# An eight-core recommendation tower: load release, warm-up products and two fills moved

**Profiler page.** How to read it: one execution, slowest core, us unless ns; L and a number is a source line. 1 busy time by engine, 2 the same in 40 slices (tenths; PEclk the granted TensorE clock), 3 DMA queues, 4 the chain that set the end, 5 groups by cost and what they waited for, 6 DMA issues and landing times.

```text
span 174.2 us, 2698 instructions; the slowest of 8 cores (171.5 to 174.2 us)
## 1 busy us (share of the span) xinstructions
PE 163.4 (94%) x1041; PEld 147.6 (85%) x1041; DVE 117.9 (68%) x155; ACT 99.0 (57%) x123; POOL 26.9 (15%) x21
## 2 busy tenths in 40 slices
PE   6738999999998999999999999979999999999983
PEld 5536999998886889999998888879999988888982
DVE  3204599696667774876464999867793469998831
ACT  2214583956834656455547978573524298777620
POOL 2400038800300303532422100000000000000000
PEclk9987999999999999999999999999999999999999
DMA  5959899999999996463639699999998556898000
GB/s 115 254 141 246 240 329 329 317 316 339 313 275 313 334 299 236 135 229 124 188 98 316 145 300 324 277 340 366 331 328 311 182 193 177 244 267 311 20 0 0
DMA packets 12867, 41.81 MB, mean 240 GB/s; under 512 B 2591, under 2 KB 2719, under 8 KB 12854
## 3 DMA queue, kind: packets, MB, share of 16 engines
q1 hardware_dynamic: 10550, 37.44, 66.9%
q0 software_dynamic: 2304, 4.20, 9.7%
HBM read 45.82 MB, written 0.00 MB: 263 GB/s over the span
## 4 chain that ended last, share of the span: by engine, by line
PE 75%; DMA 11%; DVE 6%; ACT 3%; issue 3%; DVEq 0%; POOLq 0%; ACTq 0%
PE acc_ps L385 13%; PE acc_ps L387 13%; PE acc_ps L386 13%; PE acc_ps L458 9%; PE acc_ps L460 9%; PE acc_ps L459 9%; DMA wraw<-units 6%; PE fill_ps L353 6%; DVE wsp L662 4%; DMA rows<-tables,lists 4%; ACT wsp L476 2%; PE acc_ps L364 1%; DMA num_sb<-numbers 1%; ACT pair L509 1%; PE acc_ps L359 1%
## 5 line engine op out<-in xcount | busy, mean ns | idle before, releaser
L662 DVE TENSOR_TENSOR wsp<-wraw,wsp 128x1024 fp32r<-128x1024 f32 x69 | 82.8, 1222 | 32.3 <-ACT wsp L476 29.0
L476 ACT ACTIVATE wsp<-wraw 128x1024 fp32r<-128x1024 f32 x69 | 72.1, 1060 | 36.7 <-PE acc_ps L387 18.5
L385 PE MATMUL acc_ps<-X,wsp 128*128 128x256 f32 x192 | 55.2, 288 | 0.6 <-DVE X L679 0.6
L387 PE MATMUL acc_ps<-X,wsp 128*128 128x256 f32 x192 | 54.4, 283 | 0.0
L386 PE MATMUL acc_ps<-X,wsp 128*128 128x256 f32 x192 | 54.3, 283 | 0.0
L458 PE MATMUL acc_ps<-wsp,X 128*128 128x512 f32 (+1 forms) x114 | 43.4, 380 | 0.0
L460 PE MATMUL acc_ps<-wsp,X 128*128 128x512 f32 (+1 forms) x114 | 42.5, 373 | 0.0
L459 PE MATMUL acc_ps<-wsp,X 128*128 128x512 f32 (+1 forms) x114 | 42.5, 373 | 0.0
L385 PEld LDWEIGHTS acc_ps<-X,wsp 128*128 128x128 f32 x192 | 36.8, 192 | 1.0 <-issue 1.0
L386 PEld LDWEIGHTS acc_ps<-X,wsp 128*128 128x128 f32 x192 | 36.8, 192 | 0.1
L387 PEld LDWEIGHTS acc_ps<-X,wsp 128*128 128x128 f32 x192 | 36.8, 191 | 0.0
(11 more groups left out here) (72 smaller groups left out, 63.6 us busy)
## 6 DMA issues: line engine op xcount, KB each, us to landing
wraw<-units SPq DMA_DIRECT2D x69, 512.0 KB, 9.0
late<-late_bias SPq DMA_DIRECT2D x1, 640.0 KB, 18.1
pair<-dense SPq DMA_DIRECT2D x1, 324.0 KB
staged<-bias_rows SPq DMA_DIRECT2D x1, 141.1 KB
rows<-tables,lists POOLq DMA_INDIRECT x8, 11.6
rem<-tables,lists POOLq DMA_INDIRECT x8, 6.5
ident<-ident_in SPq DMA_DIRECT2D x1, 72.0 KB, 4.6
num_sb<-numbers SPq DMA_DIRECT2D x1, 48.0 KB, 1.9
```

What stands on the lines that cost most here:

```text
L385: pe.matmul(out, w[:, 0, :], x[:, :, 0, :], start=first, stop=False)
L387: mm = pe.matmul(out, w[:, 1, :], x[:, :, 0, :], start=False, stop=last)
L476: act.activation(wsp[:, u % SPLIT, 0, :], wraw[:, u % RAW, :], ACT.Copy).then_inc(w_hi, 1)
L662: dve.tensor_tensor(wsp[:, u % SPLIT, 1, :], wraw[:, u % RAW, :], wsp[:, u % SPLIT, 0, :].bitcast(f32), ALU.subtract).then_inc(w_split, 1)
```

**Timings so far.**

| what | before |
| --- | --- |
| median of 3 runs | 175.09 us (175.09 to 175.21) |
| the profiled execution's own time | 176.03 us |
| its span on the slowest core (core 4) | 174.2 us |
| spans of the other cores | 171.5 to 173.9 us |
| PE busy | 163.4 us (94%) |
| DVE, ACT, POOL busy | 117.9, 99.0, 26.9 us |
| DMA moved | 41.81 MB, mean 240 GB/s |
| share of PE in the chain that ended last | 75% |
| share of DMA in it | 11% |

**Computes.**

```python
e = jnp.stack([tbl_f[ids[:, f]] for f in range(8)], axis=1)        # (1024, 8, 1024)
t = jnp.tanh(relu(e[:, not_idx] @ Wn1 + bn1) @ Wn2 + bn2)          # two fields
iv = e.at[:, not_idx, :].set(t)
def pair_fuse(pairs, W1, b1, W2, b2):
    v = concatenate([iv[:, pairs[:, 0]], iv[:, pairs[:, 1]]], axis=-1)
    return relu(v @ W1 + b1) @ W2 + b2                             # 2048 -> 1024 -> 1024
z = (and_out.sum(1) + or_out.sum(1) + unpaired fields) / count
h = relu(concatenate([z, dense_ctx]) @ W_top1 + b_top1)            # 1040 -> 512
y = relu(h @ W_top2 + b_top2) @ W_top3                             # 512 -> 256 -> 1
```

**Patch.** Loads 2 and later are issued once the gather of slot 0 has landed; before, slot 1's gather was waited for too. The warm-up products ahead of the first transposes become 28 instead of 18, and the eight between and behind the first three fills go. The four `field` fills of the first half move on by one part each, the first of them from behind unit n2,1+0 part 1 to behind unit n2,1+1 part 0; and the `relu` fill of the second half of o1 moves from unit a1,1+0 to a1,1+1. The row gathers are as they were.

```diff
-WARM_UPS, WARM_BETWEEN, WARM_MORE = 18, 3, 2
+WARM_UPS = 28
...
-    + [Fill(AT["n2", 1] + u, p, "field", s, 0) for s, (u, p) in zip(FIRST + SECOND, ((0, 1), (1, 0), (1, 1), (2, 0)))]
+    + [Fill(AT["n2", 1] + u, p, "field", s, 0) for s, (u, p) in zip(FIRST + SECOND, ((1, 0), (1, 1), (2, 0), (2, 1)))]
...
-       from_stage("relu", AT["a1", 1], 1, X_OR, 1, "o1"),
+       from_stage("relu", AT["a1", 1] + 1, 1, X_OR, 1, "o1"),
...
-            for s in range(NOTS):
-                sp.wait_ge(row_in[s], 16)
+            sp.wait_ge(row_in[0], 16)
             for u in range(2, RAW):
                 load(u)
...
             for n, f in fills_at(-1):
                 fill(n, f)
-                warm_up(acc_ps[0], WARM_BETWEEN if f.slot == 0 else WARM_MORE)
```

**After the run.** New time over old: 0.9866, so faster.

| | before | after |
| --- | --- | --- |
| median | 175.09 us (174.96 to 175.21) | 173.36 us (171.93 to 175.44) |
| ratio | | 0.9866, 95% interval 0.9827 to 0.9904 |

What follows compares the result with a forecast made beforehand. The prediction took TensorE to bound the kernel from its first product on. An earlier front (2.4 us) and two vanished waits (1.4 us) summed to 3.8 us, 175.1 to 171.3, stated as 171.5 us for a slightly later row 1, range 170.5 to 173.2.

Steps and rivals of the forecast that it cites:

- TensorE bounds the kernel, so an earlier start moves the end as much: From the first product at 16.63 us: TensorE almost never waits, so time gained there moves the end equally, unless loads become late.
- First product at 14.2 instead of 16.6: Front: without warm-ups between, row 1's transpose starts at about 12.8 us and the first product at 14.2, 2.4 us less.
- the whole 2.4 us: Front: the gain expected at the first product from having no warm-ups between the first transposes.
- The 28 warm-ups end by 10.7, before row 0, and delay nothing: Front: 28 warm-ups, at most 0.325 us each, end by 10.7 us, delay nothing and shorten the idle time.
- Weight loads that start 1.6 us earlier suffice: Front: loads start about 1.6 us earlier, less than TensorE's 2.4, yet enough, as weights wait behind ScalarE and VectorE.
- Both waits in front of the moved fills vanish, 1.4 us: Later fills: waits of 0.9 us (staged result) and 0.6 us (placed rows) should both vanish, 1.4 us.
- The clock should stay at 1.00: Front: with 28 warm-ups shortening the idle time, TensorE's granted clock should stay at 1.00.
- The price named for it, 1.9 us: Thin stretch, 11 to 14 us: if the clock falls, some 3.7 us of products run at half rate, costing 1.9 us.
- the sum of 171.5 us: Whole kernel: 3.8 us less than 175.1 gives 171.3 us, stated as 171.5 for a slightly later row 1.
- the alternative that the forecast gave, 173.3 us: Whole kernel: about 173.3 us if the clock falls in the thin stretch from 11 to 14 us; no separate chance given.
- Loads overtake row 1's gather, hold it 3 us, the clock falls, and the time is 175.8: Front, strongest way to the other side: 3 us hold plus 1.9 for the clock, about 175.8 us; slower had chance 0.05.

**Why the time fell, and why it stopped at 173.4.**

The main cause of the gain has two parts. First, two waits of TensorE are gone. Transposes stood in front of data that VectorE had not finished, 0.6 to 1.1 us on every core (the placed rows) and 0.6 to 0.9 us on three of the eight (the staged result); one part later the data was there. With these two moves alone the kernel ran at a ratio of 0.9887 (0.9794 to 0.998) to before. Second, the front keeps its clock and is shorter. Before, on core 4, TensorE had no work for 3.88 us, its clock fell from 2.4 to 1.2 GHz, and 5.30 us passed from row 0's first transposes (11.33) to the first product (16.63). After, it was 3.06 us (10.98 to 14.04). Most of that is the clock: with 28 warm-ups in front and the eight between still there, the same distance was 3.69 us at full clock, so about 1.6 of the 2.2 us are the clock's and 0.6 the removed warm-ups'. The change with 18 in front gave only a ratio of 0.9925 (0.9891 to 0.9959); there 79 of 80 cores lost their clock, which here means a mean granted clock below 0.995 over the span. The kernel before shows the same by itself: three of its cores kept the clock, among them core 3, and took 3.69 us from row 0's transposes to the first product.

```profile
core 3: 172.5 us, clock 1.000
11.04 0.63 PE L353 MATMUL fill_ps<-ident,rows 128*128 128x128 f32 x4 [2.74 <-DMA rows<-tables,lists]
14.73 0.35 PE L385 MATMUL acc_ps<-X,wsp 128*128 128x256 f32 x1 [0.56 <-DVE X L679]
```

The eight warm-ups that went had kept TensorE busy for longer than 0.6 us, but in their place it waits: on core 4 0.34 us for row 1 and 1.22 for the split of row 1's first blocks, which was 0.56 before. After the change the front hangs mostly on the landing of row 1; the first product follows 1.5 to 2.0 us behind the start of its transposes.

The main cause of the rest, why the median is 173.4 and not 171.9 us, is that a core now and then loses its clock. Over the full change's ten executions 10 of 80 cores did (7 of 64 in the eight that the ratios count). The three executions without a fall took 171.68 to 171.93 us, the seven with one or more 173.27 to 175.44. Putting the eight warm-ups back between row 0's transposes and the first product took the falls to 0 of 48 cores; beside it the full change had 6 of 48 and the kernel before 33 of 88. The times were 172.50 us for that kernel and 173.60 for the full change (ratios 0.9844 and 0.9857 to before, intervals overlapping, so these two are not told apart by the ratio, only by their spread and their falls).

The measured 173.36 us lies 1.9 us above the forecast of 171.5 and just above its range, 170.5 to 173.2; the ratio of 0.9866 taken of 175.09 would be 172.7, inside it.

Point by point:

- "TensorE bounds the kernel, so an earlier start moves the end as much": held. On core 4 the first product came 2.6 us earlier, the remainder was 1.8 us shorter, and the span fell by 4.4 us. The two waits removed there were 0.89 and 0.58 us; the other 0.3 us of the 1.8 stay unexplained. On core 2, whose only wait at these fills had been 0.6 us, the remainder fell by 0.6 us (156.4 to 155.8).
- "First product at 14.2 instead of 16.6": held on core 4, 14.04, of which 0.35 us is row 0's earlier start there and not the change. The other cores ranged from 12.92 to 15.25.
- The reason given for it was only partly right. The forecast put the whole 2.4 us down to the warm-ups between and took the longer warm-up in front as a safeguard. With the eight kept and 28 in front the distance was already 3.69 us instead of 5.30, so the clock is the larger share. This could have been read before, on core 3 of the kernel before (the lines above).
- "The 28 warm-ups end by 10.7, before row 0, and delay nothing": they ended at 10.11 on core 4, but on four of the eight cores they ran past the landing of row 0 and held its transposes back, by up to 1.2 us. They cost nothing measurable for another reason: row 1 was still waited for.
- "Weight loads that start 1.6 us earlier suffice": held. On core 4 the first released load was issued at 10.86 in place of 12.51, and TensorE met no wait for weights. With the loads held until both rows had landed the kernel ran at 0.9834 (0.977 to 0.9897) to before, beside 0.9866 for the full change, so the release is not part of the measurable gain.
- "Both waits in front of the moved fills vanish, 1.4 us": held on core 4, where they were 1.5 us together. Five of the eight cores had only the wait for the placed rows, 0.6 to 0.7 us.
- "The clock should stay at 1.00": this is the step that failed, on one core in eight. The price named for it, 1.9 us, was right in the median: cores with a fall took 171.6 us and cores without 169.7 or 169.8. It is not one price, though. The low stretch was 3.4 us long on core 3 of the profiled execution and 6.8 on core 6, and the two slowest cores with a fall ended at 173.0 and 173.6 us. So the sum of 171.5 us describes an execution in which all eight cores keep the clock (171.7 to 171.9), and the alternative that the forecast gave, 173.3 us, describes the usual one. What was missed is the count: if cores fall independently, one in eight for a core makes about two executions in three with a fall (an estimate); it was seven of ten, and the slowest core is the time.
- "Loads overtake row 1's gather, hold it 3 us, the clock falls, and the time is 175.8" (the terms given for it add up to 176.2): did not happen in the median. But something like it did on core 6 of the profiled execution, which took 175.44 us. Row 1's transposes waited there until 13.78 and the clock fell. From 11.9 to 13.4 us no bytes moved, and the issue of the second released load took 2.15 us, where the other seven cores show at most 0.81 for any load in the first 20 us. A second profile of the full change has one such core (issue 1.90 us, transposes at 13.44). With the loads held back the latest core waited until 13.01. So a share of the early loads in such delays is neither shown nor excluded.

In the kernel with 18 warm-ups in front and none between, TensorE was idle for 2.3 to 3.9 us ahead of row 0 on the eight profiled cores and had little work after, and 79 of 80 cores lost the clock. Such an idle time alone does not decide it: in the kernel before, with 2.2 to 3.9 us of it and eight warm-ups behind, three of eight cores kept the clock. The Trainium skill, TensorE: Matmul & The Clock Gate, Part 1, "What's actually happening", says of this clock that "the default state is throttled, and activity releases the throttle", which agrees with both. It also says that the window over which activity is watched is free-running and is not reset when a kernel starts. That would explain why the same program keeps the clock on one core and loses it on the next (in the profiled execution after the change core 4 kept it and core 3 lost it, with 0.49 and 0.58 us of work for TensorE between 12 and 14 us); the runs show the chance, not its source.

**What to carry to other kernels.**

Work that only keeps the clock is cheap while the engine waits for a first transfer, and here it had to reach up to the real work: with ten warm-ups fewer in front, nearly every core ran its first products at half rate. Removing filler from a stretch with little other work shortens each core's path, by less than the filler's length where another wait takes its place, but can cost a fall of the clock on a few cores. With eight cores the time is that of the unlucky one, so compare 0.6 us for all against 1.9 us or more with the chance that any of eight meets it. Here the kernel that kept the filler and only lengthened the front lost nothing by it: 172.50 us beside 173.60. And read every core of the profile before: two groups of cores with different clocks are an experiment that has already been run.

**What the hardware showed that was not expected.**

- In the profiled execution after the change the clock fell on core 3 after a stretch in which TensorE was not idle: transposes and the first product filled 0.58 of the 2 us before, and its longest gap there was 1.02 us. Core 4 had almost the same (0.49 us, longest gap 1.22 us) and kept its clock.
- How long the clock stays down varies: 3.4 us on core 3, from about 14.1 to 17.5, but 6.8 us on core 6, from about 14.4 to 21.2, although its products ran without a pause from 15.25. With 18 warm-ups in front it was 6.8 us on five cores and 10.2 on three.
- All eight cores together run products at a granted 1.00 for most of the span, with TensorE busy for 94% of it before. The Trainium skill, TensorE: Matmul & The Clock Gate, section "Seeing it yourself", tells of a limit of 1.95 GHz once three cores of a die run dense matmuls; no stretch of these runs shows one, and the measured 1.00 decides for this kernel.
